# An eight-core layer-norm, attention-projection and gated-FFN kernel: order of unit 1's vector work, unit 2's product order, and where up units are staged

### Which function is being tuned?

```python
def _layernorm(x, axis=-1, eps=1e-5):
    m = jnp.mean(x, axis=axis, keepdims=True)
    v = jnp.var(x, axis=axis, keepdims=True)
    return (x - m) / jnp.sqrt(v + eps)
...
# x: (4, 2048, 4096); weight: (4096, 4096); gate_w, up_w: (11008, 4096) int32; down_w: (4096, 11008) int32
xn = _layernorm(x, axis=-1)
attn = jnp.einsum('bsi,oi->bso', xn, weight) + bias
gate = silu(einsum('bsd,od->bso', xn, gate_w) * gate_s)
up = einsum('bsd,od->bso', xn, up_w) * up_s
ffn = einsum('bsd,od->bso', gate * up, down_w) * down_s
out = x + attn + ffn
```

### What was edited?

Four things are done. DVE's program finishes unit 1 (both remaining adds and the three remaining products of the pair) before it makes any sum of unit 2. Unit 2 runs P2 second instead of fourth. Up units are staged in a free area (26 to 32 KB) and no longer in `acc`. SyncE issues the first eight accumulator loads ahead of its wait for the last pair instead of behind that pair's store.

```diff
--- before.py
+++ after.py
@@ -40,7 +40,8 @@
 ORDER = ("P1", "P5", "P6", "P2", "P7", "P3", "P4")
 FIRST = [(0, "P1"), (0, "P2"), (0, "P5"), (1, "P1"), (1, "P2"), (1, "P5"), (0, "P6"), (0, "P3"),
          (0, "P7"), (1, "P6"), (1, "P3"), (1, "P7"), (0, "P4"), (1, "P4")]
-MM_ORDER = FIRST + [(u, p) for u in range(2, NU) for p in ORDER]
+SECOND = [(2, p) for p in ("P1", "P2", "P5", "P6", "P7", "P3", "P4")]
+MM_ORDER = FIRST + SECOND + [(u, p) for u in range(3, NU) for p in ORDER]
 MM = {x: n + 1 for n, x in enumerate(MM_ORDER)}
 
 SM = {(u, p): 4 * u + n + 1 for u in range(NU) for n, p in enumerate(("S1", "S3", "S2", "S4"))}
@@ -146,6 +147,7 @@
 
     sil = area(0, 8).bitcast(F32)
     zs = area(8, 6).bitcast(F32)
+    zs1 = area(26, 6).bitcast(F32)
     hf = area(14, 8)
     sqb = area(14, 8).bitcast(BF16)
     mr = area(22, 4)
@@ -232,7 +234,7 @@
 
 
     def zst(u, i):
-        return (acc if u % 2 else zs)[:, i * HT:(i + 1) * HT]
+        return (zs1 if u % 2 else zs)[:, i * HT:(i + 1) * HT]
 
 
 
@@ -245,7 +247,22 @@
         def _(sy):
             sy.dma_start(bias_sb[:, :], bs).then_inc(s_cst, 16)
             sy.dma_start(scl_sb[:, 0:3], scl).then_inc(s_cst, 16)
+            def h_load(c, f, block, landed):
+                k0, kc = KC0[c], KC[c]
+                sy.dma_start(hg(c, f, 0, kc), hfd[block, :, k0 * HT:(k0 + kc) * HT]).then_inc(landed, 16)
+
+            def a_load(q, b):
+                t, th = divmod(b, 2)
+                src = xf if stage(q) == 0 else yac
+                r0 = (t * DTP + tile_of(q)) * 128
+                sy.dma_start(acb(q, b), src[r0:r0 + 128, th * HT:(th + 1) * HT]
+                             ).then_inc(s_ald[slot_of(q)][b], 16)
+
             for j in range(JH):
+                if j == JH - 1:
+                    for q in range(2):
+                        for b in (0, 3, 1, 2):
+                            a_load(q, b)
                 sy.wait_ge(s_h, HB[j, "21"])
                 sl = (j % 2) * 4 * HT
                 sy.dma_start(
@@ -253,20 +270,6 @@
                     hf[:, sl:sl + 4 * HT].rearrange("p (f n) -> p f n", f=4),
                 ).then_inc(s_hst[j % 2], 16)
 
-            def h_load(c, f, block, landed):
-                k0, kc = KC0[c], KC[c]
-                sy.dma_start(hg(c, f, 0, kc), hfd[block, :, k0 * HT:(k0 + kc) * HT]).then_inc(landed, 16)
-
-            def a_load(q, b):
-                t, th = divmod(b, 2)
-                src = xf if stage(q) == 0 else yac
-                r0 = (t * DTP + tile_of(q)) * 128
-                sy.dma_start(acb(q, b), src[r0:r0 + 128, th * HT:(th + 1) * HT]
-                             ).then_inc(s_ald[slot_of(q)][b], 16)
-
-            for q in range(2):
-                for b in (0, 3, 1, 2):
-                    a_load(q, b)
             sy.wait_ge(s_hst[0], 16 * ((JH + 1) // 2))
             sy.wait_ge(s_hst[1], 16 * (JH // 2))
             for q in range(NU - NGU):
@@ -586,7 +589,20 @@
             h11(1)
 
 
-            for u in range(1, NGU):
+            add22(1)
+            v.wait_ge(s_add, AD[1, "22"])
+            hmul(0, "22", 2, zst(1, 1), silt(3))
+            add12(1)
+            v.wait_ge(s_add, AD[1, "12"])
+            hmul(0, "12", 3, zst(1, 2), silt(1))
+            v.wait_ge(s_mm, MM[1, "P4"])
+            hmul(0, "21", 1, zb(1), silt(2))
+            sum1(2)
+            sum3(2)
+            sum2(2)
+            sum4(2)
+
+            for u in range(2, NGU):
                 j, isup = divmod(u, 2)
                 if u > 1:
                     add11(u)
```

More of the change, by code:

```diff
@@ L247, in _ @@
             sy.dma_start(scl_sb[:, 0:3], scl).then_inc(s_cst, 16)
[L248 to L254, removed]
             def h_load(c, f, block, landed):
@@ L265, in a_load @@
                              ).then_inc(s_ald[slot_of(q)][b], 16)
-            for q in range(2):
-                for b in (0, 3, 1, 2):
-                    a_load(q, b)
+            for j in range(JH):
+                if j == JH - 1:
+                    for q in range(2):
+                        for b in (0, 3, 1, 2):
+                            a_load(q, b)
+                sy.wait_ge(s_h, HB[j, "21"])
+                sl = (j % 2) * 4 * HT
+                sy.dma_start(
+                    hfd[:, :, j * HT:(j + 1) * HT].rearrange("f p n -> p f n"),
+                    hf[:, sl:sl + 4 * HT].rearrange("p (f n) -> p f n", f=4),
+                ).then_inc(s_hst[j % 2], 16)
             sy.wait_ge(s_hst[0], 16 * ((JH + 1) // 2))
```

### What does the profiler show before the change?

One profiled execution on the slowest core, in us unless ns is written; L12 is line 12 of the kernel. 1 busy time (PEld: TensorE's weight loads), 2 busy tenths in 40 slices (PEclk: granted clock), 3 DMA queues, 4 the chain that ended last, 5 costly groups with the idle time before them and its releaser, 6 DMA issues.

```text
span 3639.5 us, 41498 instructions; the slowest of 8 cores (3605.5 to 3639.5 us)
## 1 busy us (share of the span) xinstructions
PE 3575.0 (98%) x16368; PEld 1607.0 (44%) x16368; DVE 1400.4 (38%) x1544; ACT 308.9 (8%) x452; POOL 187.5 (5%) x320
## 2 busy tenths in 40 slices
PE   6899999999999999999999999999999999999999
PEld 2344444444444444444444444444444444444444
DVE  5323333333333323333333334334544454445443
ACT  3111111111111111111111110000000000000000
POOL 1000000000000000000000000000000000000000
PEclk9789999999999999999999999999999999999999
DMA  9445555555555555555555557887888879987885
GB/s 139 70 86 93 100 97 100 101 96 99 99 96 95 102 95 102 99 102 94 101 94 100 96 101 155 198 199 170 187 197 200 180 166 216 207 183 167 187 181 146
DMA packets 155661, 481.91 MB, mean 132 GB/s; under 512 B 13648, under 2 KB 43856, under 8 KB 127824
## 3 DMA queue, kind: packets, MB, share of 16 engines
q0 software_dynamic: 63936, 312.50, 51.8%
q1 hardware_dynamic: 58128, 105.94, 9.5%
q10 hardware_dynamic: 33408, 60.83, 4.7%
HBM read 708.33 MB, written 83.36 MB: 218 GB/s over the span
## 4 chain that ended last, share of the span: by engine, by line
PE 95%; DMA 3%; DVE 1%; issue 1%; POOL 0%; ACT 0%; DVEq 0%; SPq 0%; POOLq 0%; ACTq 0%
PE ps L371 95%; DMA mem<-xf 2%; DMA mem<-dw 1%; POOL mem L305 0%; DMA mem<-gp 0%; DVE mem L498 0%; DVE mem L632 0%; DVE mem L449 0%; DVE mem L444 0%; DVE mem L505 0%; DVE mem L557 0%; DVE mem L661 0%; ACT mem L724 0%; DVE mem L456 0%; DVE mem L666 0%
## 5 line engine op out<-in xcount | busy, mean ns | idle before, releaser
L371 PE MATMUL ps<-mem 128*128 128x512 f16 x16240 | 3539.6, 382 | 34.2 <-DVE mem L521 13.8
L371 PEld LDWEIGHTS ps<-mem 128*128 128x128 f16 x16240 | 1595.2, 98 | 1978.6 <-issue 132.0
L515 DVE TENSOR_TENSOR mem<-ps,mem 128x512 f32<-128x512 f32 x86 | 59.5, 691 | 1210.7 <-PE ps L371 1210.7
L444 DVE TENSOR_TENSOR mem<-mem 128x2048 f16<-128x2048 f16 (+2 forms) x150 | 177.1, 1181 | 32.8 <-DMA mem<-gp 24.1
L449 DVE TENSOR_TENSOR mem<-mem 128x2048 f16<-128x2048 f16 (+2 forms) x150 | 177.4, 1182 | 0.0
L463 DVE TENSOR_TENSOR mem<-mem 128x2048 f16<-128x2048 f16 (+2 forms) x150 | 177.0, 1180 | 0.9 <-PE ps L371 0.7
L456 DVE TENSOR_TENSOR mem<-mem 128x2048 f16<-128x2048 f16 (+2 forms) x150 | 177.0, 1180 | 0.0
L661 DVE SCALAR_TENSOR_TENSOR mem<-ps,scl_sb,mem 128x512 f32<-128x512 f32 x144 | 108.0, 750 | 178.7 <-PE ps L371 178.7
L757 ACT ACTIVATE mem<-mem,scl_sb 128x512 f32<-128x512 f32 x129 | 93.0, 722 | 390.9 <-DVE mem L515 158.5
L745 ACT COPY mem<-ps 128x512 f32<-128x512 f32 x86 | 50.3, 585 | 833.1 <-PE ps L371 833.1
L321 POOL DMA_DIRECT2D mem<-dw x96 | 67.4, 702 | 984.0 <-PE ps L371 959.4
(11 more groups left out here) (46 smaller groups left out, 369.5 us busy)
## 6 DMA issues: line engine op xcount, KB each, us to landing
mem<-gp POOLq DMA_DIRECT2D x86, 1024.0 KB, 9.4
mem<-up POOLq DMA_DIRECT2D x86, 1024.0 KB, 11.0
mem<-dw POOLq DMA_DIRECT2D x64, 896.0 KB, 10.0
yac<-mem ACTq DMA_DIRECT2D x168, 256.0 KB, 7.8
mem<-yac SPq DMA_DIRECT2D x168, 256.0 KB, 7.3
mem<-wt POOLq DMA_DIRECT2D x32, 1024.0 KB, 11.0
mem<-dw POOLq DMA_DIRECT2D x32, 960.0 KB, 11.0
hfd<-mem SPq DMA_DIRECT2D x43, 512.0 KB, 11.8
```

Source lines behind the costliest of these rows:

```text
L371: i = t.matmul(out, lhs(k), form(k), start=(start and k == 0), stop=(k == n - 1), skip_group_check=True)
L444: v.tensor_add(wsm(0, n), quad(u, 1, 0, n), quad(u, 1, 1, n)).then_inc(s_sum, 1)
L515: v.tensor_add(zst(u, 0) if u % 2 else silt(0), wb(u), zst(u, 0)).then_inc(s_add, 1)
```

### What were the times without the change?

| | |
|---|---|
| time, median of 3 runs | 3615.33 us (3615.29 to 4086.64) |
| the profiled execution, its own time | 3641.03 us |
| its span, slowest core (core 0) | 3639.5 us |
| spans of the 8 cores | 3605.5 to 3639.5 us |
| span of core 5 | 3612.1 us |
| PE busy | 3575.0 us, 98% |
| DVE busy | 1400.4 us, 38% |
| ACT busy | 308.9 us, 8% |
| mean granted clock, cores 0 and 1 | 0.988 |
| mean granted clock, cores 2 to 7 | 0.995 to 0.996 |

### Did it help?

Faster: a run takes 0.55% less time than it did.

The time after is 3597.69 us, against 3615.59 us before; the ratio is 0.9945, 95% interval 0.9928 to 0.9963. Between the two times lie 17.9 us or 0.5%; the ratio, taken of 3615.59 us, gives 19.9 us (interval 13 to 26 us). The ratio is the better measure: the times are medians of five executions each, and those in which the cores of a die ran at a lower clock count in them but are left out of the ratio.

The account below looks back on a forecast made before the run. The matmul engine, busy 98% of the span, was taken as the bound, so gains come only from its waits: 12.1 + 7.4 + 1.7 = 21.2 us, less about 1, so 3615 - 20 = 3595 us, range 3587 to 3605.

Parts of the forecast that it names:

- First wait: Early on, the matmul engine's 13.9 us wait for the vector engine's add of unit 1: 48 matmuls fill it, gaining 12.1 us.
- slow matmuls: Early on, the eight half-rate matmuls after the old 13.9 us stall go away, worth some 1.7 us.
- a late transfer: Unit 3's bottom-half weights queue behind two transfers; landing late takes back up to 4 us, about 1 in the sum.
- What is left of it: At P5 of unit 2, about 1.8 us of waiting remains for sum1, which ends at 132.5.
- The later wait: Eviction in the first projection unit: accumulator loads land during the last pair, so the whole 7.4 us goes.
- The slower end: The core that ends last runs at granted clock 0.81; over 160 us that costs 27 us and gives 3622 us.

### Why the prediction held

- **The main cause.** The work is done in units of seven matrix products, P1 to P7, and the time fell because two waits of the matmul engine are gone. The vector engine no longer holds the add that P4 of unit 1 waits for behind sums whose weights have not landed: with this order alone the mean span of the cores fell by 9.8 us. And the first accumulator loads are issued before the last pair of gate and up units ends: with the new staging and these early loads alone it fell by 8.5 us. Running P2 second in unit 2 adds some 1.8 us to the first (close to what these runs resolve), and nothing by itself: alone it left a wait of 14.5 us whole, at a ratio of 1.0009 (0.9994 to 1.0025). Moving the staging tiles without the early loads changed the mean span by 0.3 us.
- **First wait removed: right, its size nearly so.** The prediction had P4 of unit 1, P1 and P2 of unit 2 fill the wait of 13.9 us. It gave 12.1 us for that plus 1.7 us for slow matmuls, less about 1 us for a late transfer: 12.8 us. Over the cores, waits between 100 and 200 us fell from 13.1 us on average to 2.8 us, and the engine did 218 matmuls instead of 162.5 between 110 and 160 us (cores 2 to 7 of before), which at 0.216 us is 12.0 us. Part of the 0.8 us too much is that the wait was read on one core, at 13.9 us.
- **What is left of it: the kind was right, the parts weren't complete.** The prediction left 1.8 us of waiting at P5 of unit 2, for the sum of its late weights, and up to 4 us at P4 of unit 2 for the late bottom half of unit 3's weights. On the slowest core (core 4) it was 2.51 us and 0.87 us; core 5, on which the 1.8 us were worked out, didn't wait at P5 at all, since its transfer came sooner (8.2 us from issue to sum, 11.0 us on core 4). Four of the eight cores waited there. The prediction left out a third wait: with P2 moved away, P7 of unit 2 follows P6 at once and waits 0.82 us for the copy that frees the bank. The same 0.8 us appeared wherever P2 ran second.
- **Slow matmuls behind a wait: counted at the first wait, missed at the second.** The later wait, for an eviction in the first projection unit that needs its accumulator loaded, was put at 7.4 us, the figure of one core, with nothing for the clock. Over the cores it was 5.3 to 8.3 us, 6.6 us on average, but its removal took 8.5 us off the mean span. The rest is the clock, 2.2 us by the matmuls counted in the trace before (146.2 in 40 us where 187 fit): on core 5 before, it was granted 1.00 until about 2182, then 0.50, with 6 matmuls in 2 us in place of 11. Weight loads of core 5 behind this wait, 0.43 us apart (start, duration):

```profile
2185.34 0.15 PEld L371 LDWEIGHTS ps<-mem 128*128 128x128 f16 x1 [0.28 <-issue]
2185.77 0.15 PEld L371 LDWEIGHTS ps<-mem 128*128 128x128 f16 x1 [0.28 <-issue]
```

  The Trainium skill, page "TensorE: Matmul & The Clock Gate", section "Part 1: The HAM clock gate (the "warmup" mystery)", gives 426.7 ns from start to start of a 512-column matmul when the array is cold, and 215.7 ns when warm. The trace agrees: one weight load, and so one matmul, each 0.43 us behind the wait, and elsewhere 9268 matmuls in 2000 us, 0.216 us each.
- **From the cores to the metric: no gap is shown.** The forecast was for the slowest core, read on core 5. The mean core gained 20.1 us and the slowest core 19.9 us by the ratio, with an interval from 13 to 26 us; the 17.9 us between the two medians lie inside it. In the changed kernel core 4 ended last, with 2.51 + 0.82 + 0.87 us of waits in unit 2 and one more of 2.9 us in a down pass that core 5 didn't have:

```profile
PE ps L374 <- DVE mem L677: 2.9, 1, 2.9
PE ps L374 <- DVE mem L682: 0.4, 1, 0.4
```

  Such a wait of 1 to 3 us at the down pass' eviction appears on some cores in the kernel before as well (1.3 us on core 5, 2.1 us on core 7), so it is no work of the change; the 0.4 us of the second line stand on every core, before and after.
- **That 20 us were met is partly luck.** The first wait was put at 12.8 us and gave 12.0, the second at 7.4 and gave 8.5: the waits were read on a core with long ones and the copy's 0.8 us left out, and against that 2.2 us of slow matmuls behind the second were left out. The two errors, of 0.8 and 1.1 us, nearly cancel.
- **The slower end didn't come.** The prediction's risk was a core held at granted clock 0.81, as cores 0 and 1 were in the profiled execution before (3639.5 and 3632.4 us). In the profiled execution after, all cores had 0.998 or 0.999 over the whole span. The change does nothing for or against such a stretch, so its absence there says nothing of the change.

### What carries over to other kernels?

In a fixed-order engine, look at what stands in front of each short operation that a busy engine waits for: here an add behind a sum that needed a late load cost 13 us of waiting, and moving it ahead gained 9.8 us. Fill what remains of a wait with products whose inputs are there, but count what the displaced product was hiding; here it covered a copy of 0.8 us. A buffer that two stages share can delay the second stage's first loads: here giving the first stage its own memory was worth nothing by itself and, with the loads issued earlier, 8.5 us.

### What did the hardware show beyond that?

A wait costs more than its length when the clock falls in it, and the same length may or may not bring this. After a wait of 5.7 us (the vector engine's order changed alone, core 0) and of 2.2 us (with P2 second besides, core 1) the granted clock was 0.50; after one of 2.51 us in the changed kernel (core 4) it stayed at 1.00. The last two cores, in this order:

```profile
130.00:132.00 2.00, 0.99 (x5) 0.26 (x3) 0.20 (x1) 0.00 (x0) 0.00 (x0) 1.00 1.02 144
132.00:134.00 2.00, 0.83 (x4) 0.42 (x5) 2.00 (x2) 0.00 (x0) 0.00 (x0) 0.98 1.04 169
134.00:136.00 2.00, 2.00 (x6) 0.75 (x5) 1.83 (x3) 0.00 (x0) 0.00 (x0) 0.50 0.97 138
136.00:138.00 2.00, 2.00 (x8) 0.75 (x7) 1.30 (x2) 0.00 (x0) 0.53 (x1) 0.67 1.05 170
```

```profile
130.00:132.00 2.00, 0.98 (x5) 0.25 (x3) 0.00 (x0) 0.00 (x0) 0.00 (x0) 1.00 0.92 154
132.00:134.00 2.00, 0.51 (x3) 0.30 (x4) 1.88 (x2) 0.00 (x0) 0.00 (x0) 1.00 1.06 166
134.00:136.00 2.00, 2.00 (x11) 0.90 (x10) 1.83 (x3) 0.00 (x0) 0.00 (x0) 1.00 1.02 161
136.00:138.00 2.00, 2.00 (x11) 0.88 (x9) 1.61 (x2) 0.58 (x1) 0.45 (x1) 1.00 1.01 161
```

In the first, 6 matmuls run between 134 and 136 us at 0.50; in the second 11, at 1.00. Even within one execution the same wait went both ways: in that of the changed kernel core 6 waited 2.5 us as core 4 did, and between 136 and 138 us it was at 0.50, with 6 matmuls. What decides between the two, these runs don't show.
